# Graph-attention stack on one core: two score rows fetched through DRAM instead of transposed on TensorE

**Trace summary.** The page is one execution under the profiler, slowest core; times in us unless marked ns, Lnnn a source line. Parts: engine busy times, 40 slices in busy tenths (PEclk is TensorE's granted clock), DMA queues, the critical chain, the costliest instruction groups (busy, mean ns, idle before and its releaser), DMA issues.

```text
span 1075.6 us, 24775 instructions
## 1 busy us (share of the span) xinstructions
PE 1043.0 (97%) x8196; PEld 1010.5 (94%) x8196; DVE 761.4 (71%) x3193; ACT 845.7 (79%) x2540; POOL 751.1 (70%) x1011
## 2 busy tenths in 40 slices
PE   8999999999999999999999999999999999999995
PEld 6789999999999999999999999999999999999884
DVE  4876777777777777777777777778777777777532
ACT  3488788888888888888887888888887888887752
POOL 3466777877677786767778676777877676777662
PEclk9999999999999999999999999999999999999998
DMA  6000011000011000111110011101000111000000
GB/s 201 20 21 21 21 30 30 20 23 21 30 31 31 30 15 19 30 31 31 31 31 15 18 31 30 31 30 31 17 16 30 31 31 30 21 11 11 3 17 21
DMA packets 39555, 30.83 MB, mean 29 GB/s; under 512 B 2434, under 2 KB 39426, under 8 KB 39427
## 3 DMA queue, kind: packets, MB, share of 16 engines
q1 hardware_dynamic: 39136, 29.11, 9.0%
q10 hardware_dynamic: 292, 0.15, 0.1%
HBM read 20.86 MB, written 8.39 MB: 27 GB/s over the span
## 4 chain that ended last, share of the span: by engine, by line
PE 59%; POOL 18%; ACT 12%; issue 6%; DVE 5%; DVEq 0%; POOLq 0%; ACTq 0%
PE bank_d L899 17%; PE bank_c L688 15%; PE bank_a L688 12%; PE bank_b L688 5%; POOL p L490 4%; POOL relu_l L512 3%; POOL h_l L496 3%; PE bank_c L854 3%; ACT z L1164 2%; DVE x L1467 2%; PE bank_d L688 2%; ACT att_p L1086 2%; POOL norm_rstd L435 2%; POOL elu L522 1%; ACT proj L1114 1%
## 5 line engine op out<-in xcount | busy, mean ns | idle before, releaser
L496 POOL TENSOR_TENSOR h_l<-h_s,h_h 128x512 fp32r<-128x512 f32 x128 | 163.1, 1290 | 19.2 <-ACT h_h L1190 15.5
L688 PE MATMUL bank_c<-p_t,proj 128*128 128x128 f32 x1024 | 133.2, 278 | 1.8 <-ACT p_t L1178 1.1
L1158 ACT COPY proj<-bank_c 128x344 f32<-128x344 f32 x192 | 86.3, 450 | 55.1 <-PE bank_c L688 53.0
L688 PEld LDWEIGHTS bank_c<-p_t,proj 128*128 128x128 f32 x1024 | 121.7, 191 | 3.6 <-ACT p_t L1178 1.5
L1582 DVE SCALAR_TENSOR_TENSOR h_s<-elu,bank_c 128x512 f32<-128x512 f32 x128 | 85.4, 686 | 49.1 <-POOL elu L517 48.9
L435 POOL TENSOR_TENSOR norm_rstd<-norm_var_eps,half_c 128x2 f32<-128x2 f32 x160 | 111.3, 696 | 7.6
L899 PE MATMUL bank_d<-wo_h,h_l 128*128 128x258 f32 x512 | 106.4, 289 | 0.3 <-POOL h_l L496 0.2
L688 PE MATMUL bank_c<-wh_h,xt_l 128*128 128x344 f32 x384 | 103.7, 351 | 0.3 <-ACT proj L1158 0.3
L899 PE MATMUL bank_d<-wo_h,h_h 128*128 128x258 f32 x512 | 103.2, 283 | 0.0
L899 PE MATMUL bank_d<-wo_l,h_h 128*128 128x258 f32 x512 | 102.7, 282 | 0.0
L1172 ACT ACTIVATE p<-z,neg_max 128x128 f32<-128x128 f32 x256 | 99.9, 403 | 0.0
(11 more groups left out here) (195 smaller groups left out, 3368.1 us busy)
## 6 DMA issues: line engine op xcount, KB each, us to landing
xt_s<-x_t_in_dram SPq DMA_DIRECT2D x64, 128.0 KB, 2.9
x<-x_in_dram SPq DMA_DIRECT2D x32, 256.0 KB, 2.9
out_dram<-result SPq DMA_DIRECT2D x32, 256.0 KB, 3.3
wh_stage<-wh_in_dram SPq DMA_DIRECT2D x4, 256.0 KB, 4.8
h_s<-wo_in_dram SPq DMA_DIRECT2D x1, 1024.0 KB, 8.5
p<-w_t_in_dram SPq DMA_DIRECT2D x1, 512.0 KB, 4.1
p_t<-ff_in_dram SPq DMA_DIRECT2D x2, 256.0 KB, 4.3
w_s<-w_in_dram SPq DMA_DIRECT2D x1, 256.0 KB, 2.8
```

Source lines behind the costliest of these rows:

```text
L496: pool.tensor_tensor(h_l[:, h, :, :, :], h_s[:, h, :, :, :], h_h[:, h, :, :, :].bitcast(F32), ALU.subtract).then_inc(h_lo, 1)
L688: last = nc.tensor.matmul(dst, left, right, start=(k == 0), stop=(k == len(pairs) - 1 and not open_end))
L1158: nc.scalar.copy(proj3[:, b, third * FILL:(third + 1) * FILL], (bank_c1 if k else bank_c0)[:, 0:FILL]).then_inc(head_proj_kept, 1)
```

**Timings so far.**

| what | value |
|---|---|
| median of 3 runs | 1077.36 us |
| the profiled execution | 1077.38 us, span 1075.6 us |
| TensorE matmul (PE) | 1043.0 us, 97% of the span, 8196 instructions |
| ScalarE (ACT) | 845.7 us, 79% |
| VectorE (DVE) | 761.4 us, 71% |
| GpSimd (POOL) | 751.1 us, 70% |
| DMA, queue 1 | 29.11 MB, 9.0% of 16 engines |
| chain that ended last | PE 59%, POOL 18%, ACT 12%, issue 6%, DVE 5% |

**Reference program.**

```python
# layer 0; layer 1 and both parts of layer 3 form the scores in the same way
Wh = x @ W
e_src, e_dst = Wh @ a_src, Wh @ a_dst
logits = leaky_relu(e_src[:, :, None] + e_dst[:, None, :])
attn = softmax(where(adj == 0, -inf, logits))
out = attn @ Wh
# layer 3
h = elu(gat_heads(x3, W_heads, a_heads))          # 4 heads, concatenated
out = elu(gat_heads(h, W_out, a_out))
y = relu(out @ w1 + b1) @ w2 + b2 + out
y = layernorm(y) * gamma + beta
# after every layer: x = layernorm(x + layer(x))
```

**Patch.** Layer 0's attention (att0) and the output attention (att4) no longer have `scores` on TensorE. SyncE sends their two score columns (2 x 128 floats) by DMA to a line in DRAM, and a second DMA reads the line back into all 128 partitions; `top` reads that tile and writes its result into the same PSUM bank as before. The transposed x3 moves from bank d1 to bank a0, with new waits. All engines' lists of steps are in a new order, and the last lag goes from 12 to 10.

```diff
+HEADS_AFTER_A = 2
-LAST_LAG = 12
+LAST_LAG = 10
...
+                if lined:
+                    self.row = sb(f"{name}_row", [P, G, P])
+                    self.line = nc.dram_tensor(f"{name}_line", (G, P), F32).ap()
+                    self.sent = sem(f"{name}_sent")
...
+            def send(s, att):
+                if att is att0:
+                    sp.wait_ge(proj0_kept, s.n)
+                else:
+                    sp.wait_ge(proj4_kept, s.n * G)
+                if s.again:
+                    sp.wait_ge(att.scored, s.before * 16)
+                sp.dma_start(att.line.rearrange("b n -> n b"), att.d.rearrange("p b k -> p (b k)"),
+                             allow_slow_non_contiguous=True)\
+                    .then_inc(att.sent, 16)
+
+            def fetch(s, att):
+                if s.again:
+                    sp.wait_ge(att.maxing, s.before * 3 - 2)
+                sp.wait_ge(att.sent, s.n * 16)
+                sp.dma_start(att.row[:, :, :].rearrange("p b n -> p (b n)"),
+                             over_rows(att.line.rearrange("b n -> (b n)"))).then_inc(att.scored, 16)
...
-            def a_scores(s):
-                pe.wait_ge(proj0_kept, s.n)
-                scores(s, att0)
...
             def c_transpose(s):
-                if s.third:
-                    pe.wait_ge(relu_made, s.two_before)
-                elif not s.again:
-                    pe.wait_ge(attended, WH_COLUMNS)
+                pe.wait_ge(proj0_kept, min(s.n + HEADS_AFTER_A, UNITS))
                 pe.wait_ge(norm2.done, s.n)
-                transpose_x(x3, bank_d1).then_inc(xt3, 1)
+                transpose_x(x3, bank_a0).then_inc(xt3, 1)
...
             def d_project(s, b):
-                else:
-                    pe.wait_ge(lo3, min(s.n + 1, UNITS))
+                elif s.again:
+                    pe.wait_ge(relu_made, s.before)
...
-            def d_scores(s):
-                pe.wait_ge(proj4_kept, s.n * G)
-                scores(s, att4)
...
             def d_ff2(s):
                 pe.wait_ge(proj0_kept, min(s.n + OUT_AFTER_A, UNITS))
+                pe.wait_ge(lo3, min(s.n + OUT_AFTER_A - HEADS_AFTER_A, UNITS))
...
             def top(s, att):
-                dve.wait_ge(att.scored, s.n)
+                dve.wait_ge(att.scored, s.n * 16 if att.lined else s.n)
                 for b in range(G):
-                    last = masked_max(att.scores[b], att.scores[b], att.top[:, b:b + 1])
+                    last = masked_max(att.scores[b], att.row[:, b, :] if att.lined else att.scores[b],
+                                      att.top[:, b:b + 1])
```

The new order on TensorE, the middle units only (the other engines' lists are reordered too):

```diff
+                u.main(4, c_project, 1)
+                u.main(4, c_scores, 0)
+                u.main(5, d_project, 0)
+                u.main(4, c_project, 2)
+                u.main(4, c_scores, 1)
+                u.main(6, d_ff2)
+                u.main(5, d_project, 1)
+                u.main(2, a_turn)
+                u.main(3, b_convolve, 0)
+                u.main(3, b_convolve, 1)
+                u.main(4, c_project, 3)
+                u.main(2, a_mix)
+                u.main(4, c_project, 4)
+                u.main(3, b_conv_project, 0)
+                u.main(4, c_project, 5)
+                u.main(4, c_turn, 0)
+                u.main(3, b_conv_project, 1)
+                u.main(2, b_transpose)
+                u.main(4, c_turn, 1)
+                u.main(2, b_project)
+                u.main(4, c_mix, 0)
+                u.main(5, d_turn)
+                u.main(2, b_scores)
+                u.main(4, c_mix, 1)
+                u.main(5, d_mix)
+                u.main(1, a_project)
+                u.main(4, c_mix, 2)
+                u.main(2, b_turn)
+                u.main(3, c_transpose)
+                u.main(4, c_mix, 3)
+                u.main(2, b_mix)
+                u.main(5, d_ff1)
+                u.main(3, c_project, 0)
```

More of the change, by code:

```diff
@@ L401, in turn @@
             def turn(u):
[L402 to L406, removed]
-                u.at(4, load_vectors)
[L408 to L415, removed]
+                u.early(9, store)
+                u.at(3, load_heads)
+                u.late(3, send, att0)
+                u.main(3, load_next_xt)
+                u.at(4, load_l2)
+                u.early(3, send, att0)
+                u.early(3, load_next_xt)
+                u.late(4, load_next)
+                u.early(3, fetch, att0)
+                u.main(3, send, att0)
+                u.at(3, load_out)
+                u.at(4, load_vectors)
+                u.main(3, fetch, att0)
+                u.main(9, store)
+                u.early(4, load_next)
+                u.late(7, send, att4)
+                u.late(10, store)
+                u.late(3, fetch, att0)
+                u.main(6, send, att4)
+                u.late(7, fetch, att4)
+                u.early(6, send, att4)
+                u.at(3, load_ff)
+                u.main(6, fetch, att4)
+                u.early(6, fetch, att4)
+                u.main(3, load_next)
+                u.late(2, load_next_xt)
             run_turns(turn)
@@ L636, in turn @@
[L636 to L647, removed]
@@ new lines, in turn @@
+                u.main(6, variance_eps, norm4)
+                u.at(2, low_heads, 0)
+                u.early(3, b_bias)
+                u.late(2, rstd, norm0)
+                u.main(2, variance_eps, norm0)
+                u.main(2, rstd, norm0)
+                u.main(4, c_normalise, 1)
+                u.main(6, rstd, norm4)
+                u.early(4, c_normalise, 1)
+                u.at(2, low_heads, 1)
+                u.late(6, rstd, norm3)
+                u.at(2, low_l2)
+                u.at(3, low_ff, 0)
@@ new lines, in turn @@
+                u.early(5, d_normalise)
+                u.late(1, a_low)
+                u.early(3, variance_eps, norm2)
+                u.main(5, d_normalise)
+                u.main(3, variance_eps, norm2)
+                u.early(3, rstd, norm2)
+                u.late(5, d_normalise)
+                u.late(4, c_elu_less, 0)
+                u.main(3, rstd, norm2)
+                u.main(4, c_elu_less, 0)
+                u.late(3, variance_eps, norm2)
+                u.at(4, low_out_columns)
@@ new lines, in turn @@
+                u.early(6, shift, norm4)
+                u.late(5, d_elu_less)
+                u.early(5, d_output_low)
+                u.main(6, shift, norm4)
+                u.early(4, c_elu_less, 2)
+                u.early(4, c_elu_less, 3)
+                u.main(5, d_output_low)
+                u.late(4, c_head_low, 0)
+                u.late(4, c_elu_less, 3)
+                u.at(3, low_out, 0)
+                u.main(4, c_elu_less, 2)
+                u.main(4, c_elu_less, 3)
+                u.main(4, c_head_low, 1)
@@ L957, in turn @@
[L957 to L968, removed]
@@ L1020, in turn @@
[L1020 to L1024 removed]
+                u.early(4, c_project, 1)
+                u.late(4, c_project, 1)
+                u.late(4, c_scores, 0)
+                u.main(4, c_project, 1)
+                u.main(4, c_scores, 0)
+                u.unit(31, 6, spare, 14, bank_b0)
@@ new lines, in turn @@
+                u.unit(30, 6, spare, 12, bank_b0)
+                u.late(6, d_ff1)
+                u.late(3, b_mix)
+                u.late(4, c_project, 2)
+                u.main(5, d_project, 0)
+                u.early(4, c_scores, 0)
+                u.late(5, d_project, 0)
+                u.early(5, d_project, 0)
+                u.at(0, spread_head, 0)
+                u.main(4, c_project, 2)
+                u.early(6, d_ff2)
+                u.early(4, c_project, 2)
+                u.late(4, c_scores, 1)
@@ new lines, in turn @@
+                u.at(0, spread_head, 1)
+                u.at(0, spread_head, 2)
+                u.main(4, c_scores, 1)
+                u.unit(1, 2, spare, 19, bank_c0, HEAD_READ)
+                u.unit(0, 2, spare, 36, bank_b1, L1_READ)
+                u.early(2, a_turn)
+                u.late(4, c_project, 3)
+                u.early(5, d_project, 1)
+                u.main(6, d_ff2)
+                u.early(4, c_scores, 1)
+                u.main(5, d_project, 1)
+                u.early(2, a_mix)
@@ new lines, in turn @@
+                u.main(4, c_project, 3)
+                u.early(4, c_project, 3)
+                u.main(2, a_mix)
+                u.late(2, a_mix)
+                u.unit(0, 3, spare, 3, bank_c0, HEAD_READ)
+                u.early(3, b_conv_project, 0)
+                u.early(4, c_project, 4)
+                u.main(4, c_project, 4)
+                u.late(4, c_project, 5)
+                u.late(4, c_turn, 0)
+                u.late(3, b_conv_project, 0)
+                u.main(3, b_conv_project, 0)
@@ new lines, in turn @@
+                u.early(3, b_conv_project, 1)
+                u.main(4, c_project, 5)
+                u.main(4, c_turn, 0)
+                u.main(3, b_conv_project, 1)
```

(281 more changed lines are left out.)

567 lines of the change are left out of this document (123 added, 444 removed).

**Estimate beforehand.** The prediction took TensorE to bound the kernel: 1077.4 - 24.4 (transposes) + 6 (last unit's output attention at the end) + 1 (start) + 1 (bank a0 ring) = 1061 us, between 1049 and 1078.

**Outcome.** The edit cost 55.7% of the run time.

| | before | after |
|---|---|---|
| median | 1077.22 us (4 runs, 1076.70 to 1077.97) | 1676.74 us (4 runs, 1670.80 to 1686.96) |
| profiled execution, span | 1077.38, 1075.6 us | 1681.76, 1680.0 us |
| TensorE busy | 1043.0 us, 97% | 1195.3 us, 71% |
| VectorE busy | 761.4 us, 71% | 764.7 us, 46% |
| granted TensorE clock | 0.997 | 0.836 |

The changed kernel takes 1.557 times as long as before (95% interval 1.549 to 1.566), 599.5 us more. The forecast was 1061 us.

The account below looks back on a forecast made before the run.

Parts of the forecast that it names:

- two DMAs in a row, about 6 us: Score column to row: a load takes 2.9 us, so two DMAs about 6 us, where a transpose took half a microsecond.
- It lies beside other work, some 20 us of TensorE's list: Mid-kernel, both attentions: latency hidden by some 20 us of other TensorE steps between projection and turn of the weights.
- 24.4 us off TensorE are worth their whole time: Four transposes taken out of each unit: 24.4 us saved over 32 units, fully gained unless a new wait appears.
- The 0.38 us of a pair of transposes: TensorE, between 400 and 800 us: predicted saving of 0.38 us for each pair of graphs.
- VectorE reads the row from another tile at about the same cost: VectorE's read of the score row: moving it to another tile leaves its cost about the same.
- 1 us to the start: Start of the kernel: loads and weight preparation lie beside the added latency, so plus 1 us.
- the ring of waits that the transposed x3 makes through bank a0: Bank a0, between projection and feed-forward: holding transposed x3 ties four stages into one ring; 1 us allowed.
- The strongest way to the other side: Sends slow or behind SyncE's other waits, TensorE waiting every unit; 1.0 us each gives 1093 us; slower had chance 0.12.
- The bound of 0.5 us: TensorE's wait in every unit: over 0.5 us is enough to lose the gain.
- SyncE's other waits: SyncE's list: sends might stand behind its other waits, making TensorE wait in every unit; over 0.5 us loses the gain.
- a forecast gain of 0.76 us a unit: TensorE, each unit: four transposes removed, two from bank a and two from bank d, saving 0.76 us.

**Why the prediction was wrong.**

**The main cause.** Each of the two sends of a unit writes 256 single floats into one kilobyte of DRAM, and it takes 8.36 us from its issue until the DMA that waits for it can go. Putting the row back into 128 partitions takes 4.9 us more. VectorE's list has the maximum that needs the row about 5 us behind the column, so it stands still for 8.6 us twice in each of 32 units, 553 us of waits against a loss of 599 us. Three runs carry this. With both DMAs out and the transposes back the kernel took 1098.4 us; with only the sends left out (and a row of other floats fetched), 1111.2 us. With the floats of one attention written 256 bytes apart and those of the other in pairs, at 1.92 and 2.96 us a send, it took 1146.9 us.

**The step that failed: "two DMAs in a row, about 6 us".** The forecast took the landing time of a 128 KB load with long runs, 2.9 us, for both transfers. The fetch took 4.9 us and the send 8.36 us, so the row came after 13.0 to 13.6 us. A load tells nothing of a scatter of 4-byte writes, and the kernel before had none to read a time from. The size decided: with about 5 us covered, 6 us would have cost an estimated 1 us a wait, and 13 us cost 8 to 9. Most of the send lies behind the DMA engines' last packet, from 906.5 to 913.2 us in the turn shown. The Trainium skill, DMA: Bandwidth & Descriptors, section Anatomy of one DMA — SWDGE (gpsimd) path, says of DMAs issued from GpSimd that most of their fixed cost of about 2 us is the receipt from the memory written to, and that HBM is the heaviest target; carried over to these sends from SyncE, that figure gives an estimated 2 us. The traces agree on the place and on the kind (2.47 us into SBUF, 8.36 us into DRAM), but on the size only for the line in SBUF and where each float has 256 bytes to itself (1.92 us).

**"It lies beside other work, some 20 us of TensorE's list": failed.** With the transposes back and no DMA to wait for, TensorE's list has about 16 us between the first layer's projection and the turn of its weights (714.9 to 730.7 us) and about 12 us for the output attention (730.7 to 742.3 us), so 20 us was too much. Above all the row is not read by TensorE; it is read by VectorE, in order, and VectorE's list reaches it after 5.0 us (first layer) and 4.6 us (output layer). Everything behind it in that list waits as well, other stages' work included, and so do ScalarE, GpSimd and at last TensorE. With the first layer's steps moved back in the lists of the middle units, and the DMAs as they were, that wait fell from 8 us to under 0.1 us a turn and the kernel from 1676.7 to 1474.6 us. The cover has to be read in the list of the engine that waits first.

**"24.4 us off TensorE are worth their whole time": too large, and in this order not gained at all.** The 0.38 us of a pair of transposes is the time that their records cover, and the next product is already under way in it. In the kernel before (start, us, then us):

```profile
716.37 0.38 PE L700 MATMUL bank_d<-ident,proj 128*128 128x128 f32 x2
716.60 0.59 PE L688 MATMUL bank_c<-wh_h,xt_l 128*128 128x344 f32 x2
...
730.59 0.38 PE L700 MATMUL bank_a<-ident,proj 128*128 128x128 f32 x2
730.81 1.06 PE L688 MATMUL bank_c<-p_t,proj 128*128 128x128 f32 x8
```

From start to start a pair holds TensorE for 0.23 and 0.22 us, so the four hold it for 0.45 us a unit, an estimated 14 us in all instead of 24.4. And without the sends, with no wait for the row left to speak of, the kernel without the transposes takes 1111.2 us and 31.8 us a turn; with the transposes and without the DMAs it takes 1098.4 us and 31.4 us a turn. So in this order even an immediate send would not have made the kernel faster than before. Where the gain of a turn went was not taken apart. One candidate is on record: "VectorE reads the row from another tile at about the same cost" held only while GpSimd stood still. Without the sends the first layer's maxima took 919 ns in the median instead of 298.

**The new order had no term.** The prediction gave 1 us to the start and 1 us to the ring of waits that the transposed x3 makes through bank a0. With the transposes back in the new order the kernel is 21 us slower than before. The middle turns are as long as before, 31.4 us, so the ring costs at most 1.5 us over 23 of them; 15.8 us are lost before the fifth unit's first transposes, and 4.6 us after the 28th unit's. I placed the transposes, and another place may do better.

**The strongest way to the other side was named, with the wrong size.** The forecast said that sends of 256 single floats might be slow and make TensorE wait over 0.5 us in every unit, and priced it at 1.0 us, 1093 us in all, and gave slower a chance of 0.12. The way was right. VectorE's wait is 17.3 us a unit. The bound of 0.5 us was the sentence to act on: with a forecast gain of 0.76 us a unit against an unmeasured latency twice a unit, the range was far too narrow. SyncE's other waits, which the same sentence named, play no part: SyncE issues the fetch as soon as the send has landed (913.19 and 913.25 us).

**Clock.** The price of idling shows in the clock too: in the turn shown, after each of the two waits TensorE is granted 1.2 GHz for the first 3 us or so of its work, and 0.836 of full speed over the span. It adds little of its own. Over 18 middle turns (370.0 to 1267.4 us) a turn is 49.9 us, and 17.3 us of it are the two waits; without the sends a turn is 31.8 us. That leaves 0.7 us a turn for the clock and everything else.

**What to carry to other kernels.**

Price a round trip through memory by its slower half, the write, and by a run of that very write: 256 floats scattered into one kilobyte of DRAM took 8.4 us, 256 bytes apart 1.9, and as 8-byte pairs 3.0. Then look up in the list of the engine that consumes the result how much other work stands ahead of it, since an in-order engine stops for everything behind it; here 5 us stood there for a latency of 13. A saving forecast at 0.8 us a unit on the busiest engine is not worth a latency that hasn't been measured, and a send that nobody waited for still held up the fetch issued behind it. Price the work that is taken off a pipelined engine from the start of one instruction to the start of the next, and a new order by its first turns as well.

**What the runs showed of the hardware.**

- A DMA behind a slow one lands late although the two share no data. Issued 0.47 us behind the send, the fetch of another tensor landed after 9.4 us in the turn shown (7.2 to 11.3 us, median 8.5, over those on the chain); without the send it took 2.9 us. The Trainium skill, DMA: Bandwidth & Descriptors, section Queues, rings and completion order, says that the write which raises the semaphore lands only after every earlier write of that DMA engine; by that rule the fetch cannot be seen before the send's floats have landed, and the trace agrees (median 8.5 us, against 8.36 us for the send less the 0.47 us between the two issues).
- Reading 1 KB from one SBUF partition into 128 took 6.5 us. From DRAM just written by single floats it took 4.9 us, from DRAM just written in pairs 4.0 us, and from DRAM that nobody had written to 2.9 us.
- A maximum on VectorE that reads both the row and the mask from SBUF is held up by GpSimd. With the sends out, the first layer's took 919 ns in the median (274 to 1454) where it takes 298 ns in the changed kernel, and VectorE was busy for 802.6 us instead of 764.7. Of 128 such maxima 58 took over 350 ns, and all 58 ended 0.15 to 0.16 us after a GpSimd instruction did. With the scores read from PSUM instead, 55 of these maxima began while GpSimd computed the low part of the heads' output, as many as with the sends out, and none took over 300 ns.
